# A transformer block on eight cores: fewer groups ahead of the first scores, weights laid out by group, fewer and larger transfers of residual and output

### Which function is being tuned?

```python
def reference(x, W_kqv, W_o, W_r, W_k, W_v, mu_r, mu_k):   # x: 16 x 2048 x 1024, float32
    xn = (x - mean(x)) / sqrt(var(x) + 1e-5)
    # attention, 16 heads of 64
    K, Q, V = split(xn @ W_kqv.T, 3)
    Q, K = rope(Q), rope(K)
    probs = softmax(causal(Q @ K.T / 8))
    att = (probs @ V) @ W_o.T
    # feed-forward with a shift by one token
    prev = shift(xn, 1)
    xr = mu_r * xn + (1 - mu_r) * prev
    xk = mu_k * xn + (1 - mu_k) * prev
    ffn = sigmoid(xr @ W_r.T) * (square(relu(xk @ W_k.T)) @ W_v.T)
    return x + att + ffn
```

### Which lines change?

It makes five edits.

- Four groups (two K, two Q) stand ahead of step 0 instead of twelve; the other eight take steps 0 to 7 of block 0, and the rest of block 0's list is laid over the positions that were empty there. The start moves from step -21 to step -13.
- The eight squares of block 0's x run on VectorE (`first_sq`), not on GpSimd.
- The host lays the weights out by group, so that each partition of a group is one row of 2048 float32 (8 KB) in place of eight rows of 256 (1 KB each). Work on the host is not part of the time.
- The four loads of a block's x are issued in neighbouring steps, not in every second one.
- The residual goes in four pieces of 1024 columns in place of eight of 512, and the output in two pieces of 2048 columns in place of four of 1024.

```diff
--- before.py
+++ after.py
@@ -32,7 +32,7 @@
 UN = (8, 8, 4, 4)
 NATT = 10
 
-FIRST, LAST = -21, 64 * NBLK + 14
+FIRST, LAST = -13, 64 * NBLK + 14
 
 
 def chunks_before(b):
@@ -134,12 +134,14 @@
     order = [("K", 4, 8), ("V", 4, 8), ("r", 0, 2), ("O", 0, 4), ("Q", 4, 8), ("O", 4, 8), ("r", 2, 6), ("s", 0, 1),
              ("r", 6, 8), ("k", 0, 4), ("q", 0, 1), ("k", 4, 8), ("K", 0, 4), ("v", 0, 2), ("V", 0, 4), ("v", 2, 4),
              ("Q", 0, 4), ("v", 4, 8)]
-    out = [(-20, "s", 0, 0), (-19, "q", 0, 0)]
-    out += [(-16 + n, "K", 0, n) for n in range(4)]
-    out += [(-12 + n, "V", 0, n) for n in range(4)]
-    out += [(-8 + n, "Q", 0, n) for n in range(4)]
+    out = [(-12, "s", 0, 0), (-11, "q", 0, 0)]
+    out += [(-8 + n, "K", 0, n) for n in range(2)]
+    out += [(-6 + n, "Q", 0, n) for n in range(2)]
     for b in range(NBLK):
         j = 0
+        if b == 0:
+            out += list(zip(range(8), "VVKKVVQQ", (0,) * 8, (0, 1, 2, 3, 2, 3, 2, 3)))
+            j = 8
         for kind, lo, hi in order:
             fb = b
             if kind == "O":
@@ -154,7 +156,8 @@
                     st = 28 + (j - 26) * 34 // 18
                 if fb >= 0:
                     out.append((64 * b + st, kind, fb, n))
-                j += 1
+                if b or fb >= 0:
+                    j += 1
     out += [(64 * NBLK + 5 + n, "O", LASTB, n) for n in range(8)]
     return out
 
@@ -242,19 +245,20 @@
 
 def x_step(b, p):
 
-    return FIRST if b == 0 else step_of("Q", b - 1, 7) + 1 + 2 * p
-
-
-def res_step(b, n):
-    return (64 * b + 47 + 2 * n + (n > 1)) if n < 4 else 64 * b + 60 + 2 * (n - 4)
+    return FIRST if b == 0 else step_of("Q", b - 1, 7) + 1 + p
+
+
+def res_step(b, p):
+
+    return max(step_of("v", b, 2 * p + 1) + 1, 64 * b + (48, 52, 60, 64)[p])
 
 
 def sq_step(b, c):
-    return -21 if b == 0 else 64 * (b - 1) + 28 + c // 2
+    return FIRST if b == 0 else 64 * (b - 1) + 28 + c // 2
 
 
 def cent_step(b, c):
-    return -19 if b == 0 else 64 * (b - 1) + 29 + c // 2
+    return -11 if b == 0 else 64 * (b - 1) + 29 + c // 2
 
 
 def mul_step(b, c):
@@ -264,11 +268,11 @@
 def build_program():
     nc = bass.Bass("TRN2", target_bir_lowering=False, dynamic_dma_scratch_size=8192)
     x_h = nc.dram_tensor("x", [BSEQ, NJ, 128, CH * 512], F32, kind="ExternalInput").ap()
-    wkqv_h = nc.dram_tensor("wkqvt", [C, 3 * C], F32, kind="ExternalInput").ap()
-    wo_h = nc.dram_tensor("wot", [C, C], F32, kind="ExternalInput").ap()
-    wr_h = nc.dram_tensor("wrt", [C, C], F32, kind="ExternalInput").ap()
-    wk_h = nc.dram_tensor("wkt", [C, C], F32, kind="ExternalInput").ap()
-    wv_h = nc.dram_tensor("wvt", [C, C], F32, kind="ExternalInput").ap()
+    wkqv_h = nc.dram_tensor("wkqvt", [12, 128, 2048], F32, kind="ExternalInput").ap()
+    wo_h = nc.dram_tensor("wot", [4, 128, 2048], F32, kind="ExternalInput").ap()
+    wr_h = nc.dram_tensor("wrt", [4, 128, 2048], F32, kind="ExternalInput").ap()
+    wk_h = nc.dram_tensor("wkt", [4, 128, 2048], F32, kind="ExternalInput").ap()
+    wv_h = nc.dram_tensor("wvt", [4, 128, 2048], F32, kind="ExternalInput").ap()
     mu_h = nc.dram_tensor("mu2", [128, 2 * CH], F32, kind="ExternalInput").ap()
     maps_h = nc.dram_tensor("ropemaps", [128, 2 * T], F32, kind="ExternalInput").ap()
     y_h = nc.dram_tensor("y", [BSEQ, NJ, 128, CH * 512], F32, kind="ExternalOutput").ap()
@@ -353,14 +357,14 @@
     d_p = [sem(f"d_p{i}") for i in range(6)]
     d_r = [sem(f"d_r{i}") for i in range(2)]
     d_x = [sem(f"d_x{i}") for i in range(4)]
-    d_y = [sem(f"d_y{i}") for i in range(4)]
-    d_res = [sem(f"d_res{i}") for i in range(CH)]
+    d_y = [sem(f"d_y{i}") for i in range(2)]
+    d_res = [sem(f"d_res{i}") for i in range(4)]
     d_mu, d_map = sem("d_mu"), sem("d_map")
 
     p_fl, p_qk, p_pv, p_rope = sem("p_fl"), sem("p_qk"), sem("p_pv"), sem("p_rope")
 
-    v_init, v_fl, v_msq, v_cent, v_ln, v_dif, v_mixr, v_mixk, v_xt, v_max, v_rec, v_lsum, v_ev = (
-        sem("v_" + n) for n in ("init", "fl", "msq", "cent", "ln", "dif", "mixr", "mixk", "xt", "max", "rec",
+    v_sq, v_init, v_fl, v_msq, v_cent, v_ln, v_dif, v_mixr, v_mixk, v_xt, v_max, v_rec, v_lsum, v_ev = (
+        sem("v_" + n) for n in ("sq", "init", "fl", "msq", "cent", "ln", "dif", "mixr", "mixk", "xt", "max", "rec",
                                 "lsum", "ev"))
 
     a_fl, a_exp, a_rstd, a_rope = sem("a_fl"), sem("a_exp"), sem("a_rstd"), sem("a_rope")
@@ -451,7 +455,7 @@
             for S in range(len(SETS)):
                 if rec_step(S) + 1 == g:
                     r_turn(S)
-        for p in range(4):
+        for p in range(2):
             e.wait_ge(d_y[p], 16 * NBLK)
 
 
@@ -460,9 +464,8 @@
 
         def load_cast(w):
             h, col = srcs[GROUP[w]]
-            src = h.rearrange("(c p) f -> p c f", p=128)[:, :, 256 * col:256 * col + 256]
             wait_slot(e, w)
-            e.dma_start(out=wb3[w % NSLOT], in_=src).then_inc(d_wc[w % NSLOT], 16)
+            e.dma_start(out=wbuf[w % NSLOT][:], in_=h[col]).then_inc(d_wc[w % NSLOT], 16)
 
         def x_load(b, p):
             if b > 0:
@@ -476,7 +479,7 @@
         def x_sq(b, c):
             e.wait_ge(d_x[c // 2], 16 * (b + 1))
             if b > 1:
-                e.wait_ge(d_y[c // 2], 16 * (b - 1))
+                e.wait_ge(d_y[c // 4], 16 * (b - 1))
             e.tensor_tensor(out=f23[b % 2][:, c, :], in0=xn3[:, c, 1:513], in1=xn3[:, c, 1:513], op=OP.mult
                             ).then_inc(g_sq, 1)
 
@@ -499,16 +502,16 @@
             else:
                 e.tensor_tensor(out=f13[:, n, :], in0=f13[:, n, :], in1=f13[:, n, :], op=OP.mult).then_inc(g_f, 1)
 
-        def residual(b, n):
-            e.wait_ge(v_fl, evac("v", b, n))
-            e.dma_start(out=f2[b % 2][:][:, 512 * n:512 * n + 512],
-                        in_=x_h[b // NJ, b % NJ][:, 512 * n:512 * n + 512],
-                        accum_op=OP.add).then_inc(d_res[n], 16)
+        def residual(b, p):
+            e.wait_ge(v_fl, evac("v", b, 2 * p + 1))
+            e.dma_start(out=f2[b % 2][:][:, 1024 * p:1024 * p + 1024],
+                        in_=x_h[b // NJ, b % NJ][:, 1024 * p:1024 * p + 1024],
+                        accum_op=OP.add).then_inc(d_res[p], 16)
 
         def y_store(b, p):
-            e.wait_ge(v_fl, evac("O", b, 2 * p + 1))
-            e.dma_start(out=y_h[b // NJ, b % NJ][:, 1024 * p:1024 * p + 1024],
-                        in_=f2[b % 2][:][:, 1024 * p:1024 * p + 1024]).then_inc(d_y[p], 16)
+            e.wait_ge(v_fl, evac("O", b, 4 * p + 3))
+            e.dma_start(out=y_h[b // NJ, b % NJ][:, 2048 * p:2048 * p + 2048],
+                        in_=f2[b % 2][:][:, 2048 * p:2048 * p + 2048]).then_inc(d_y[p], 16)
 
         for p in range(4):
             x_load(0, p)
@@ -545,17 +548,17 @@
                 gate(*FILL[AT[g - 1]][1:])
             for b in range(NBLK):
                 for c in range(CH):
-                    if sq_step(b, c) == g:
+                    if b > 0 and sq_step(b, c) == g:
                         x_sq(b, c)
                 for p in range(4):
                     if b > 0 and x_step(b, p) == g:
                         x_load(b, p)
-                    if step_of("O", b, 2 * p + 1) + 1 == g:
+                    if res_step(b, p) == g:
+                        residual(b, p)
+                for p in range(2):
+                    if step_of("O", b, 4 * p + 3) + 1 == g:
                         y_store(b, p)
-                for n in range(CH):
-                    if res_step(b, n) == g:
-                        residual(b, n)
-        for p in range(4):
+        for p in range(2):
             e.wait_ge(d_y[p], 16 * NBLK)
 
 
@@ -600,8 +603,10 @@
                     e.wait_ge(v_ev, sets_before(b + 1))
             if kind in "sq":
                 for c in range(4 * half, 4 * half + 4):
-                    if kind == "q":
-                        e.wait_ge(g_sq, CH * b + c + 1)
+                    if kind == "q" and b > 0:
+                        e.wait_ge(g_sq, CH * (b - 1) + c + 1)
+                    elif kind == "q":
+                        e.wait_ge(v_sq, c + 1)
                     mm = e.matmul(out, ones[:], xn3[:, c, 1:513] if kind == "s" else f23[b % 2][:, c, :],
                                   start=(c == 0), stop=(c == CH - 1))
             else:
@@ -738,9 +743,17 @@
         e.memset(swap[:], 1.0)
         e.memset(mtile[:], 0.0).then_inc(v_init, 1)
 
+        def first_sq(c):
+            e.wait_ge(d_x[c // 2], 16)
+            e.tensor_tensor(out=f23[0][:, c, :], in0=xn3[:, c, 1:513], in1=xn3[:, c, 1:513], op=OP.mult
+                            ).then_inc(v_sq, 1)
+
         def center(b, c):
             e.wait_ge(v_fl, evac("s", b, 0))
-            e.wait_ge(g_sq, CH * b + c + 1)
+            if b > 0:
+                e.wait_ge(g_sq, CH * (b - 1) + c + 1)
+            else:
+                e.wait_ge(v_sq, c + 1)
```

(17 more changed lines are left out.)

### What did one profiled run look like?

The page is one execution under the profiler, slowest core; times in us unless marked ns, Lnnn a source line. Parts: engine busy times, 40 slices in busy tenths (PEclk is TensorE's granted clock), DMA queues, the critical chain, the costliest instruction groups (busy, mean ns, idle before and its releaser), DMA issues.

```text
span 1940.0 us, 32276 instructions; the slowest of 8 cores (1911.2 to 1940.0 us)
## 1 busy us (share of the span) xinstructions
PE 1533.8 (79%) x8690; PEld 683.0 (35%) x8832; DVE 1204.3 (62%) x1746; ACT 870.6 (45%) x1632; POOL 360.3 (19%) x458
## 2 busy tenths in 40 slices
PE   3849897887877877787779799788786887888876
PEld 1413342333333433333334344334333343333332
DVE  3627664776656676577675557486565768665563
ACT  1324353544445445455544334354344544545541
POOL 4124213310131000131011510141003210001101
PEclk8979998999889988889879899899898998987876
DMA  9998999896988978977978678979589897887795
GB/s 152 162 181 179 180 190 212 169 180 130 179 176 168 177 129 196 181 155 151 172 144 181 142 157 181 205 155 189 110 185 180 168 176 143 185 173 141 156 164 106
DMA packets 695565, 323.06 MB, mean 167 GB/s; under 512 B 615504, under 2 KB 660576, under 8 KB 695392
## 3 DMA queue, kind: packets, MB, share of 16 engines
q1 hardware_dynamic: 643712, 272.72, 69.5%
q0 software_dynamic: 51680, 48.25, 18.0%
HBM read 169.88 MB, written 31.46 MB: 104 GB/s over the span
## 4 chain that ended last, share of the span: by engine, by line
PE 53%; issue 12%; DVE 12%; DMA 10%; ACT 6%; SPq 5%; POOL 2%; DVEq 0%; another core or an unknown queue 0%; ACTq 0%; POOLq 0%
PE ps L628 28%; PE ps L650 8%; PE ps L616 5%; PE ps L692 5%; DMA xn<-x 4%; SPq L427 4%; DMA pt<-pbuf 3%; DVE nm L830 2%; PE ps L639 2%; PE ps L605 2%; ACT pbuf L910 1%; DVE xn L750 1%; PE ps L640 1%; POOL f L480 1%; ACT pbuf L916 1%
## 5 line engine op out<-in xcount | busy, mean ns | idle before, releaser
L910 ACT ACTIVATE pbuf<-ps,nm 128x128 bf16<-128x128 f32 (+11 forms) x384 | 365.6, 953 | 353.5 <-DVE nm L830 317.7
L830 DVE TENSOR_REDUCE nm<-ps 128x1 f32<-128x128 f32 (+11 forms) x384 | 388.3, 1016 | 141.4 <-PE ps L655 138.9
L650 PE MATMUL ps<-ktil,q 64*128 64x512 bf16 (+3 forms) x1280 | 363.3, 370 | 104.4 <-ACT pbuf L910 58.5
L628 PE MATMUL ps<-f,wbuf 128*128 128x512 bf16 x1469 | 384.7, 400 | 36.3 <-ACT tmp L935 9.8
L628 PE MATMUL ps<-xn,wbuf 128*128 128x512 bf16 x985 | 272.9, 420 | 60.2 <-DVE xn L753 12.9
L489 POOL CAST rb<-rec 128x256 bf16<-128x256 f32 (+1 forms) x96 | 49.3, 514 | 1060.2 <-DVE rec L856 1060.1
L914 ACT ACTIVATE pbuf<-ps,nm 128x1024 bf16<-128x1024 f32 x128 | 142.5, 1113 | 189.6 <-DVE ps L840 188.9
L840 DVE TENSOR_SCALAR_CACHE_REDUCE ps<-ps,nm 128x640 f32<-128x640 f32 (+3 forms) x128 | 139.8, 1092 | 132.7 <-PE ps L655 128.4
L650 PEld LDWEIGHTS ps<-ktil,q 64*128 64x128 bf16 x1280 | 82.5, 95 | 377.0 <-issue 360.4
L692 PE MATMUL ps<-pt,vtok 128*64 128x256 bf16 (+2 forms) x2048 | 178.2, 306 | 44.7 <-DMA pt<-pbuf 34.4
L628 PEld LDWEIGHTS ps<-f,wbuf 128*128 128x128 bf16 x1536 | 136.8, 101 | 214.3 <-issue 82.7
(11 more groups left out here) (69 smaller groups left out, 1454.4 us busy)
## 6 DMA issues: line engine op xcount, KB each, us to landing
wbuf<-wtmp SPq DMA_DIRECT2D x196, 512.0 KB, 4.4
y<-f POOLq DMA_DIRECT2D x32, 512.0 KB, 5.3
wtmp<-wbuf SPq DMA_DIRECT2D x28, 512.0 KB, 7.2
xn<-x POOLq DMA_DIRECT2D x32, 256.0 KB, 9.1
pt<-pbuf SPq DMA_TRANSPOSE x512, 4.4
f<-x POOLq DMA_DIRECT2D x64, 128.0 KB, 5.1
wbuf<-wkqvt POOLq DMA_DIRECT2D x12, 512.0 KB, 13.6
mapblk<-ropemaps SPq DMA_DIRECT2D x8, 512.0 KB, 10.5
```

The costliest lines, as they stand in the source:

```text
L628: mm = e.matmul(out, wb[:, ci, 128 * fc2:128 * fc2 + 128], rhs, start=(ci == 0), stop=(ci == CH - 1))
L650: mm = e.matmul(ps[:, co:co + N], qs, kt3[r:r + 64, h // 2, 512 * chn:512 * chn + N], start=True, stop=not D)
L830: e.tensor_reduce(out=nm[:, u:u + 1], in_=ps[:, co:co + kext], axis=AX.X, op=OP.max, negate=True).then_inc(v_max, 1)
L910: e.activation(P[:, 0:kext], ps[:, co:co + kext], AF.Exp, bias=nm[:, u:u + 1], scale=1.0, accum_out=l0[:, u:u + 1]).then_inc(a_exp, 1)
```

### How long did it take before?

| | us |
|---|---|
| median of 3 runs | 1955.85 |
| lowest, highest | 1950.11, 1957.96 |
| the profiled execution's own time | 1941.55 |
| span of the profiled execution, slowest core | 1940.0 |
| spans of the 8 cores | 1911.2 to 1940.0 |

### What was predicted before the run?

It took the kernel as bound by TensorE waiting in program order, ahead of the first projections and each block's sums. Terms 6.5 + 5 + 25 - 2 = 34.5 us off 1955.85 gave about 1921 us, range 1897 to 1946.

### Faster or slower?

New time over old: 0.9959, so close to no change.

| | before | after |
|---|---|---|
| median of 16 runs each, us | 1955.14 | 1945.99 |
| lowest, us | 1949.05 | 1939.36 |
| ratio, 95% interval | | 0.9959 (0.9945 to 0.9974) |
| mean span of the 8 cores in the profiled execution, us | 1926.1 | 1929.6 |

The change is faster by 0.4%, about 8 us, where 34.5 us were forecast. The single profiled executions do not show this gain: that of before was a short one (1941.55 us against a median of 1955). So I compare stretches, and the ratios come from the timed runs.

What follows compares the result with a forecast made beforehand.

Steps and rivals of the forecast that it cites:

- Start: squares on VectorE save 6.5 us: Ahead of the first projections: block 0's squares, done as x arrives, end sooner; roughly 6.5 us go, all on the path.
- The eight groups moved behind the first scores cost nothing: Block 0: eight groups of about 1.83 us each take positions left empty; moved, not removed, with only a little overlap counted.
- Block 0's wait for x shrinks by 5 us: TensorE's 23.8 us wait for block 1's x: 8 KB weight rows relieve the queue somewhat, 5 us counted.
- Later blocks gain 25 us: Six later waits for x, 40.3 us in all: last piece issued three steps earlier, up to 33 us, 25 counted.
- The last store costs 2 us: End of the kernel: the last store has twice the bytes of one landing in 5.3 us; 2 us lost.
- The strongest way to the other side: Block 0: full transfer engines make the wait for x outgrow the start's gain; about 1972 us, chance of slower 0.07.

### Why the gain was a quarter of the forecast

The main cause: the closer loads of x give about what was forecast for them, and the new order of the groups, together with the new layout, takes most of it back in the first 150 us. With the closer loads alone the kernel took 1932.67 us (ratio to the kernel before 0.9848). With the whole change except the order of the groups it took 1922.08 us (0.9854). With the whole change it took 1945.99 us (0.9959). (1945.99 us lies just inside the stated range, which ends at 1946; the sum that led to it was wrong in the steps below.) The loss lies ahead of block 1's sums (the group of matmuls that adds up the next block's x, which needs all of it). The mean core reaches them, and what is left behind them is, in the profiled executions:

| kernel | sums of block 1, us | from there to the end, us |
|---|---|---|
| before | 141.3 | 1784.8 |
| order alone | 145.3 | 1795.8 |
| layout alone | 143.2 | 1796.2 |
| residual and output pieces alone | 144.2 | 1791.8 |
| closer loads of x alone | 138.7 | 1776.5 |
| the whole change | 151.8 | 1777.8 |
| the change, x of block 1 ahead of the casts | 140.8 | 1769.7 |
| the change, old layout | 141.8 | 1769.2 |
| the change, both of these | 130.8 | 1767.4 |
| the change, old order | 129.1 | 1768.8 |
| the change, weights' stores issued by ScalarE | 153.3 | 1769.1 |

(The second column is the mean span of the 8 cores less the first. The last five ran later than the rest, beside a kernel before whose median was 5 to 10 us lower (1947.87 and 1944.68 us against 1953.37 to 1955.14), so they are best compared among themselves.) All kernels with the closer loads need 1767 to 1778 us behind the sums, the four with the old spacing 1785 to 1796. Among the last five the second column differs by 2.3 us and the first by 24.2: what tells them apart happens ahead of the sums.

Step by step:

- *Start: squares on VectorE save 6.5 us.* Wrong. The first projection began at 34.9 us before and at 33.9 us after, means of the cores: 1 us. The squares were in the chain, but a second path was almost as long: TensorE's sums, the mean, and then eight subtractions of the mean on VectorE of 0.69 us each, one behind the other. They had begun at 20.6 us, while the squares still ran to 21.6, and ended at 26.31 us; with the squares on VectorE they begin at 20.6 us again and end at 25.50 us. The forecast took the end of the squares as the whole gain and did not look at when the next link could have started.
- *The eight groups moved behind the first scores cost nothing.* Wrong, and this is the step that decided. The forecast counted TensorE's time alone. What moved as well is the handling of their weights: each group's first use goes with a cast by GpSimd and a store to DRAM, and five slots must be freed by such stores before the next cast. With the old order 12 casts and 7 of the 28 stores were issued before the first transpose of probabilities (at 68.9 us), with the new one 8 and 3 (at 52.3 us). The rest now runs beside the transposes: a store lands in 11.5 us in place of 6.3 and a transpose in 10.7 in place of 5.9, measured between 40 and 155 us in the changed kernel with the new and with the old order. So TensorE has its first scores 16.7 us sooner (46.2 in place of 62.9 us) and starts block 1's sums 10.5 us later. That the order does this is shown by putting it back alone; that it does so through shared transfer engines is the likely reading and was not isolated.
- *Block 0's wait for x shrinks by 5 us.* Wrong, in sign: it grew from 22.5 to 31.7 us. Two things made it grow, and both were isolated. The loads of block 1's x start four steps later than before (the last is one step later, which is all that the forecast counted) and straddle a cast that waits for a store, 7.35 us on the slowest core, so two of the four pieces stand behind it. With the closer loads in the old order all four stood ahead of it. With all four put ahead of the casts of that step the wait was 23.5 us and the kernel took 1930.25 us (0.9916), a gain of 0.4% over the change. And the long rows of the new layout, harmless with the old order (1.0010 alone), cost 0.6% with the new one: with the old layout the wait was 28.7 us and the changed kernel took 1926.72 us (0.9898). With both undone the wait was 18.3 us and the kernel took 1918.96 us (0.9839), as good as with the old order. The forecast took the long rows for a relief of this wait; they made it longer.
- *Later blocks gain 25 us.* Right in kind, and perhaps somewhat high. The six waits, 32.7 us on the mean core, all vanished in the changed kernel. With the spacing alone the stretch behind block 1's sums was 15 to 20 us shorter than in the three kernels of the same series with the old spacing, and the sums came 2.6 us sooner; the whole was 20.7 us faster by the medians and 30 us by the ratio, whose interval runs from 12 to 48 us. So some 15 to 20 us of the 33 us of waits came back as time.
- *The last store costs 2 us.* It lands 3.5 us later (8.8 against 5.3 us), but the kernel with only the residual and output pieces changed gave 0.9984 (0.9962 to 1.0007): no loss can be measured.
- *The strongest way to the other side*, that full transfer engines make block 0's wait for x grow, is what happened in kind: the wait grew by 9 us where the sum had it shrink by 5. That was too little to make the kernel slower.

What stays open: why the long rows (8 KB, the new layout) cost time only with the new order. The runs show that they do: with the new order a store lands in 9.5 us with short rows (1 KB, the old layout) and in 11.5 with long ones, with the old order in 7.0 and 6.5. They also show where much of it enters. SyncE's queue issues the transposes and the stores in program order, and from 40 to 155 us issuing one transpose took it 2.2 us in the changed kernel and 1.5 us in the same kernel with short rows (1.5 in the kernel before, 1.6 to 1.7 with long rows in the old order). In the chain of waits of that stretch SyncE's issues make up 35.7 us in the changed kernel and 5.3 us with the short rows, the landing of the stores 27.8 and 23.5 us (means of the cores). What lengthens the issue is not shown.

One mechanism was tried and not confirmed: that the stores are late because they stand in line behind the transposes. With the stores issued from ScalarE's queue they took 10.7 us to land, issuing a transpose took SyncE 2.4 us, block 1's sums began at 153.3 us, and the kernel took 1950.84 us (1.0046), worse than the change. There the mean core was as fast as before and only the slowest was slower (its span was 1930.4 against 1930.8 us, the mean time 1953.3 against 1944.3); why the cores spread was not followed. The edit also delayed the first store, from 18 to 28 us, so the run does not weigh the place in the queue alone.

### What carries over to other kernels?

Moving matmul groups to another stretch also moves their weights' loads and stores. Here the stretch that they left was not free of transfers (the transfer engines' share from 0 to 40 us was 99%); what changed was what they ran beside. Before counting such a move as free, count what each group brings to the DMA queues and which loads stand behind it in program order. A load that an engine will soon wait for belongs ahead of anything on its queue that can wait for something else: here a start four steps later put half of x behind a cast's wait that all of it could have missed. And a link that leaves the critical chain saves only as much as the next link can start sooner, so read that link's own earliest start before subtracting.

### What did the runs show of the hardware?

- Casting DMAs with 8 KB source rows in place of 1 KB rows, and nothing else changed, lowered the share of the transfer engines' time that GpSimd's queue took from 40 to 155 us from 68.4% to 57.7% (means of the cores) for the same 8.91 MB; over the whole kernel, of which the casts are a smaller part, from 18.0% to 16.7%.
- The landing time of one and the same 512 KB store, the median in 40 to 155 us, ran from 6.3 to 11.5 us between kernels that move the same weights, and putting it on a queue of its own (10.7 us) shortened it by less than 1 us.
- The share of the transfer engines' time did not foretell that landing time: 8.2 us at a share of 116% (closer loads of x alone), 11.5 us at 104% (the change).
- Issuing one transpose held SyncE's queue for 1.5 us in the kernel before, 2.2 us in the changed one and 2.4 us with the stores on ScalarE's queue, as means from 40 to 155 us.
- Effects of edits did not add: the layout alone gave 1.0010, and the layout on top of the new order and the closer loads cost 0.6%.
